# Another order of TensorE's and VectorE's steps in the eight-head attention rounds of a four-layer graph network

### What is the reference?

```python
q_dst = Q[dst]
kt = _typed_transform(K[src], W_E[l], edge_type)
scores = jnp.sum(q_dst * kt, axis=-1) / scale
scores = scores * mu[l].T[edge_type]
m = jax.ops.segment_max(scores, dst, num_segments=N)
e = jnp.exp(scores - m[dst])
s = jax.ops.segment_sum(e, dst, num_segments=N)
w = e / (s[dst] + 1e-10)
agg = jax.ops.segment_sum(V[src] * w[..., None], dst, num_segments=N)
```

### Which lines change?

Two strings change. On VectorE the weighing of quads 1 and 2 (W1, W2) comes right behind W0, ahead of the round's first product (S0). On TensorE the first query rows of the next round (N0) come ahead of the transpose of the weights (C4) and of the factor (C5); the transpose of the scores (C1) comes behind G0 and Q2, unit G4 ahead of C2 and C3, unit G5 ahead of N0, and C5 behind G6.

```diff
-    ORDER_V_DOTS = order("W0 S0 P6 R0 W1 P7 S1 t D1 A0 R1 D2 A1 W2 D3 A2 S2 W3 R2 A3 S3 A4 R3 A5")
+    ORDER_V_DOTS = order("W0 W1 W2 S0 P6 R0 P7 S1 t D1 A0 R1 D2 A1 D3 A2 S2 W3 R2 A3 S3 A4 R3 A5")
     ORDER_V_SUMS = order("W0 P12 P13 W1 P14 P15 t D1 A0 A1 D2 A2 W2 D3 A3 A4 A5 W3 B A6 A7 A8 A9 A10 A11 L")
-    ORDER_T_DOTS = order("l C1 G0 Q2 G1 G2 Q3 G3 C2 C3 G4 C4 G5 C5 N0 G6 N1 G7")
+    ORDER_T_DOTS = order("l G0 Q2 C1 G1 G2 Q3 G3 G4 C2 C3 G5 N0 C4 G6 C5 N1 G7")
```

### What does the profiler show before the change?

The page is one execution under the profiler, slowest core; times in us unless marked ns, Lnnn a source line. Parts: engine busy times, 40 slices in busy tenths (PEclk is TensorE's granted clock), DMA queues, the critical chain, the costliest instruction groups (busy, mean ns, idle before and its releaser), DMA issues. The chain is left out here.

```text
span 7264.0 us, 87703 instructions
## 1 busy us (share of the span) xinstructions
PE 4841.6 (67%) x23860; PEld 3652.3 (50%) x23860; DVE 3840.2 (53%) x9168; ACT 3583.6 (49%) x9073; POOL 3936.1 (54%) x3964
## 2 busy tenths in 40 slices
PE   4544354546887478765777896777896777895544
PEld 3444233334554355544555695555695555673332
DVE  7222132334656356584777544777544777663223
ACT  2333233224444444445665575665575666555554
POOL 0655556645773577725666334666334666315664
PEclk9555566666667666687888897888897888897666
DMA  1111233333332343426666425666425666423333
GB/s 61 48 43 48 65 91 89 93 89 100 108 108 64 100 108 108 108 81 189 194 196 189 111 78 165 194 194 191 114 78 169 194 197 195 124 92 113 92 93 86
DMA packets 395679, 864.57 MB, mean 119 GB/s; under 512 B 93353, under 2 KB 203851, under 8 KB 391763
## 3 DMA queue, kind: packets, MB, share of 16 engines
q0 software_dynamic: 209680, 608.73, 31.2%
q1 hardware_dynamic: 177296, 246.02, 10.3%
q10 hardware_dynamic: 8243, 4.30, 0.2%
HBM read 743.33 MB, written 115.44 MB: 118 GB/s over the span
## 5 line engine op out<-in xcount | busy, mean ns | idle before, releaser
L725 POOL DMA_INDIRECT ring<-tab_kv,idx_i x1044 | 1063.9, 1019 | 528.3 <-issue 297.8
L725 POOL DMA_INDIRECT ring<-tab_z,src_i x880 | 944.5, 1073 | 463.4 <-issue 243.0
L751 PE MATMUL pq<-Qs,oht 128*128 x6816 | 864.8, 258 | 349.9 <-issue 239.8
L1156 PE MATMUL pp<-ring,oh 128*128 128x256 f32 x1760 | 614.1, 505 | 631.2 <-issue 283.4
L981 DVE TENSOR_TENSOR acc<-acc,pp 128x264 f32 x1576 | 668.0, 424 | 666.3 <-PE pp L794 278.0
L751 PEld LDWEIGHTS pq<-Qs,oht 128*128 128x128 bf16 x6816 | 639.1, 107 | 586.2 <-issue 425.0
L1290 DVE TENSOR_TENSOR acc<-acc,pp 128x256 f32 x880 | 370.5, 421 | 891.1 <-DMA tab_z<-zs 285.4
L1156 PEld LDWEIGHTS pp<-ring,oh 128*128 128x128 f32 x1760 | 417.3, 252 | 828.5 <-issue 690.2
L794 PE MATMUL pp<-ring,scratch 128*128 128x264 f32 x1760 | 757.6, 570 | 107.7 <-DVE acc L981 71.6
L794 PE MATMUL pp<-ring,X 128*128 128x264 f32 x2088 | 674.7, 458 | 62.1 <-DVE acc L981 30.6
L973 DVE TENSOR_TENSOR ring<-ring 128x1024 f32<-128x1024 f32 x481 | 585.6, 1218 | 10.8 <-ACT ring L855 8.5
(11 more groups left out here) (360 smaller groups left out, 9346.4 us busy)
## 6 DMA issues: line engine op xcount, KB each, us to landing
oht<-lo_row_p SPq DMA_DIRECT2D x174, 256.0 KB
oht<-lo_row_s SPq DMA_DIRECT2D x110, 256.0 KB
drow<-in_dst SPq DMA_DIRECT2D x25, 1024.0 KB
tab_h<-hs SPq DMA_DIRECT2D x25, 1024.0 KB, 4.4
tab_kv<-X SPq DMA_DIRECT2D x50, 396.0 KB, 2.7
tab_kv<-X SPq DMA_DIRECT2D x50, 384.0 KB, 3.4
ring<-tab_kv,idx_i POOLq DMA_INDIRECT x1044
ring<-tab_z,src_i POOLq DMA_INDIRECT x880
```

Source lines behind the costliest of these rows:

```text
L725: nc.gpsimd.indirect_dma_start(out=one(w, c, 0, row), out_offset=None, in_=table, in_offset=bass.IndirectOffsetOnAxis(ap=idx[:, w * WC + c ...
L751: last = nc.tensor.matmul(o, lhs, Qs[:, bass.ds(tile_, 1), r, :].rearrange("p a d -> p (a d)"), start=(r == 0), stop=(r == 2))
L1156: last = nc.tensor.matmul(bank[:, c * D:(c + 1) * D], oh[:, b, 2 * k + c, :], ring[:, b, k, c, :], start=True, stop=True)
```

### What were the times without the change?

| | |
|---|---|
| time, median of 3 runs | 7258.85 us (7252.7 to 7265.87) |
| the profiled execution | 7265.75 us; its span 7264.0 us |
| TensorE busy | 4841.6 us (67%) |
| VectorE busy | 3840.2 us (53%) |
| ScalarE busy | 3583.6 us (49%) |
| GpSimd busy | 3936.1 us (54%) |
| products of keys and query rows (line 897) | 348, from 3342.4 to 6232.9 us, median 1.21 us |

### What was expected?

The prediction took waiting between engines to bound the eight-head passes, with no engine full. It counted 1.1 us times 87 rounds, about 96 us: 7259 - 96 = 7163 us, range 7030 to 7270.

### Faster or slower?

New time over old: 1.0037, so close to no change.

| | before | after |
|---|---|---|
| time, median | 7261.92 us (10 runs, 7252.7 to 7272.85) | 7288.32 us (9 runs, 7280.3 to 7298.63) |
| ratio after / before, 95% interval | | 1.0037 [1.0027, 1.0047] |
| the profiled execution; its span | 7265.75; 7264.0 us | 7309.24; 7307.5 us |

The changed kernel is slower by 26 us, 0.37%; 96 us faster was forecast. The profiled execution after (7309.24 us) took longer than any of the nine runs counted in its row, and its first eight-head pass begins 16 us late (3358.6 for 3342.4 us), ahead of all that the change touches.

What follows compares the result with a forecast made beforehand.

Steps and rivals of the forecast that it cites:

- 2.44 us of VectorE's work goes into idle time, up to 212 us, about half of it counted: VectorE, eight-head rounds: two weighings of 1.22 us fill the wait before the product; 1.1 us times 87, about 96 us.
- No engine is full, what bounds the stage is waiting between engines: Eight-head passes, 4900 to 5100 us: VectorE busy 150.63 of 200, TensorE 147.19, GpSimd 129.83; VectorE idles 6.1 of 24.8 us.
- Part of the wait has another cause (a gather, or late instructions): Wait before VectorE's product of keys and query rows, 3.3 us a round: part stays, so about half of 212 us counted.
- second case that the prediction looked at: Next round's product of keys and query rows on VectorE, starting at 5038.04, well after its query rows would be done.
- first case that it looked at: VectorE's product of keys and query rows starting at 5014.74, after TensorE's query rows of 5011.91 to 5014.65.
- The way to the other side: Where query rows were not late, product up to 2.44 us later; 0.6 us a round lost, 7310 us; slower: chance 0.16.

Runs made afterwards that it cites:

- two parts: The kernel before, with eight-head query rows made of two of their three bfloat16 parts, 8 matmuls instead of 12 a quad: 7246.51 us, ratio 1.0020.
- fixed tiles: The kernel before, with eight-head query rows taken from a fixed tile for each chunk instead of one a register names: 7275.07 us, ratio 1.0061.

### Why was the prediction wrong?

**The main causes of what was measured.** The kernel is 0.37% slower because the change also puts the transpose of the scores (C1) behind the third query rows (Q2), which wait for the round's first product: with C1 alone put back to the head of TensorE's round, all else as changed, the ratio to the kernel before is 0.9999. And the forecast gain did not come because the length of this kernel's round does not follow VectorE's work: with nearly all of the weighing of two quads left out, 2.1 us less a round, the kernel took 7252.9 us for 7233.1 (ratio 1.0035), and VectorE's idle time grew from 5.84 to 7.87 us a round. What the length does follow is the number of gathers: with 12 a round in place of 16 the kernel took 6874.4 us for 7244.4 (ratio 0.9488). A third fewer query-row matmuls gave 1.0020, half the gathered bytes 1.0027.

**"2.44 us of VectorE's work goes into idle time, up to 212 us, about half of it counted": the step that failed.** The prediction took a wait of VectorE's as free room, and counted 1.1 us a round as gained when work moved into it. The work did move (the wait ahead of the first product went from 285.7 us to 1.6), and the time did not fall. VectorE's idle time a round was 5.84 us before and 6.21 after; 3.28 us ahead of the first product became 1.55 ahead of the first weighing and 2.30 ahead of the scan. With VectorE's new order alone the ratio was 1.0051, and the idle time, 6.4 us a round, stood ahead of later sums. Taking work away from the later steps did not let them start earlier: the scan waits for TensorE's transpose and the additions for its sums. The worth of this wait was zero or less, not 1.1 us a round.

**"No engine is full, what bounds the stage is waiting between engines": not refuted, but one load was read too small.** The prediction read GpSimd as busy 129.83 us of 200 and stopped there. The same row counted 129 instructions. The timeline shows most gathers 1.25 us apart from start to start, 0.95 us recorded as busy and 0.30 us as "issue" behind it; with the longer ones it is 1.02 and 0.31 us on average. Sixteen of them are 16 x 1.33 = 21.2 us of a round of 24.8, more than VectorE's 18.7 or TensorE's 18.3. The busy time alone leaves out the 0.30 us between one gather and the next: 0.95 us against 1.25. That points at the gathers, whose number does set the round. It does not make GpSimd the engine that the others wait for: 3.5 us of its round are waits too, and in the kernel before the gathered rows lay ready a median of 6.4 us before their product.

**"Part of the wait has another cause (a gather, or late instructions)": right that there is one, wrong on a gather.** The prediction set half of the gain aside for such a cause. In 62 of the 67 waits ahead of the first product that are over 0.5 us, the signal of the query rows rose 0.08 us ahead of the product's start. In the second case that the prediction looked at, the recorded end of the query rows was 5036.10 us, their signal came at 5037.96 and the product began at 5038.04. (In the first case that it looked at, the signal came within 0.02 us of the recorded end.) So the wait does end with the query rows, but the rows' recorded end is not their arrival; in this case 1.9 us of the 2.66 us waited are TensorE's lateness, whose cause is open. For instructions fetched late no sign was found: from 4900 to 5200 us the ten packets of queue 8, which the page calls "instruction", came 24 to 36 us apart, and the eight waits of over 2 us ahead of a product stood anywhere from 1.6 to 29 us behind the last one.

**The way to the other side: right in kind, half in size.** The prediction named it: the product later, and behind it the transpose of the scores, the scans and the release of the gathers' buffers, 0.6 us a round, 7310 us. That is what C1's place does. The prediction gave a loss a chance of 0.16. The timeline of after shows the product that C1 now stands behind, and the scan that waits 4.63 us:

```profile
5061.16 1.21 DVE L897 TENSOR_TENSOR X<-ring,pq 128x1024 f32<-128x1024 f32 x1
...
5063.16 1.47 PE L751 MATMUL pq<-Qs,oht 128*128 x12
...
5064.47 0.27 PE L759 MATMUL pc<-ident,scw 128*128 128x128 f32 x1
...
5070.35 0.42 DVE L924 TENSOR_TENSOR_SCAN X<-pen,pc 128x128 f32<-128x128 bf16 x1 [4.63 <-DMA rt<-rec]
```

It cost 26 us over 87 rounds, 0.3 us a round, and in a second pair of kernels that differ only in C1's place 0.3% again (1.0083 and 1.0051). The idle time ahead of the gathers follows the loss, 783.0 us before, 819.5 after, and 786.5 with C1 put back; in this kernel GpSimd waits for TensorE's sums and VectorE's products before it fills a buffer again (before, 95.2 us of the idle time ahead of the gathers into `H` ended with a sum, and 42.4 us ahead of all gathers with a product). That the loss comes by this way is argued, not shown: the chain between single waits was not followed.

**What the parts are worth together.** With C1 in its old place, VectorE's new order costs 0.51% alone, and together with the early query rows and the other moves of TensorE's it comes out at 0.9999. So those moves give something back, and whether they would gain by themselves, with VectorE's order of before, was not run. Why weighing three quads ahead costs by itself was not tested; in that kernel VectorE idles 2.51 us a round ahead of one late addition of a sum (A4) and 1.57 ahead of another (A3), 0.50 and 0.49 before.

### What carries over to other kernels?

Before moving work into a wait, leave that work out altogether and measure: here 2.1 us less of VectorE's work a round gained nothing, so moving 2.44 us of it promised nothing either. Then make one load after another smaller (bytes, matmuls, gathers) until the time follows; count an engine's instructions in a stretch and multiply by the spacing of their starts, as 65% busy was 85% taken here. In rounds tied together by semaphores a wait taken away can come back at other steps (here 3.28 us went and 3.85 us came), and the sum of all idle times of a round, compared over two orders, shows it (5.84 and 6.21 us). A load that sets the time need not be an engine that others wait for: compare when its results land with when they are needed (here a median of 6.4 us earlier). Moving a short step at the head of a long chain (the transpose of the scores, 0.27 us) behind one that waits cost more than its length, 0.3 us a round: change such a step by itself.

### What did the runs show of the hardware?

In this case many of TensorE's signals came later than the records of its matmuls say. C1's signal came on average 2.1 us after its recorded end before (80 rounds in which it could be matched, 64% over 1 us), 2.8 us after, 1.3 us with C1 put back, and 0.8 us with 12 gathers a round; with half the bytes it was 1.2 us, with two parts 1.4, with fixed tiles 1.2. The signals of the query rows came on average 2.2 us after the recorded end of their last matmul before (295 cases with a signal within 8 us), 1.7 us with half the bytes, 1.7 with two parts and 2.0 with fixed tiles. In the timeline above C1's record ends at 5064.74, its signal rose at 5070.32, and the scan began at 5070.35; several signals then came close together (two of query rows, C1 and two sums between 5069.60 and 5072.67, with none recorded between 5063.33 and 5069.60; some signals are missing in the record, 49 of 348 for the query rows of the kernel before). So a matmul's recorded end does not tell here when its result was signalled: this signal rose 5.6 us after it. Half the bytes, fewer matmuls and fixed addresses left VectorE's idle time at 5.7 to 6.0 us a round, so none of these takes the waits away; with fewer gathers the lateness of C1 was smaller (0.8 us for 2.1), but with another order it changed too (2.8 and 1.3 us), so this hints at a tie between the two and does not show it. That stays open, and with it the way in which the gathers set the round.

In the kernel before the granted clock stood at 1.00 or at 0.50 and at no other level, in 258 records each, so the 0.82 of a stretch is their mean. Twelve matmuls of query rows took 2.74 us from 5011.91 us on, where it was 0.50 (windows view 5011.90 to 5014.70), and started 0.213 us apart; they took 1.47 us from 5015.98 us on, where it was 1.00 (5015.90 to 5017.50), and started 0.109 us apart. With a third fewer query-row matmuls the granted clock was 0.75 in place of 0.82 in the same stretch, 3600 to 4000 us, and with 12 gathers a round, and TensorE busy 323.8 us of 400 for 296.8, it was 0.89. Sixteen matmuls 0.109 us apart in each of the 16 rounds of that stretch are 28 us less work, by an estimate from these rows, and TensorE was busy 18 us less. The matmuls that were left took longer: those of query rows 0.165 us each (83.92 us, x510) for 0.149 (114.28 us, x765), those of the sums (line 794) 0.338 us (172.15 us, x509) for 0.330 (166.33 us, x504). So the work taken away was in part paid back, while the granted clock was lower.
